# A new order of the parts of a lightning-attention and expert block on one NeuronCore

## The chip, the cores and the metric

The kernel runs on one core of one Trainium2 chip. The metric is the device time of one execution in microseconds. The engines are TensorE (PE, with its weight loads shown as PEld), VectorE (DVE), ScalarE (ACT), GpSimd (POOL) and SyncE (SP, which issues most of the transfers). Each engine works through its own list of instructions in the order in which they were written, and waits in front of an instruction until the semaphores that it names have reached their values.

## The reference

The input `x` has 8 batches of 256 tokens by 256 features, in float32.

```
x = x + attn(layernorm(x));   x = x + ffn(layernorm(x))

attn: q, k, v = silu(x Wq), silu(x Wk), silu(x Wv), 16 heads of 16 features
      causal linear attention with a decay per head, in chunks of 128 tokens:
        scores = (q k^T) * D;  o = scores v + (q S) * q_decay
        S = chunk_decay * S + (k * k_decay)^T v
      o = o * sigmoid((x Wg1) Wg2)
      o = o * rsqrt(mean over the 16 features of a head (o^2) + eps) * norm_w
      return o Wo
ffn:  route = sigmoid(x router_w), 8 experts, the best one takes the token
      h = silu(x gate_w[e]) * (x up_w[e]);  out = (h down_w[e]) * route of the best
```

## The kernel before, in words

The work has two stages. The first goes over the 8 batches, called pairs here (two chunks of 128 tokens each): LN1, the four projections (each in three passes of high and low parts), the scores, the weighting with values, the gate, the root of the heads' mean square, the output projection, LN2, the router's logits, the choice of an expert and the token's place among that expert's rows. Each pair's finished rows are scattered to a buffer in DRAM, sorted by expert (`sorted_rows`). The second stage goes over 23 slots of 128 sorted rows and runs the expert network on each. The change touches only the first stage.

Every engine has a loop over `n` with a list of parts, and each part is called with its own pair: `part(n + 1)` prepares the next pair, `part(n - 1)` finishes the pair before. This list is the order of that engine; nothing plans it at run time. The parts that matter here:

- VectorE: `apply_decay(n, t, c)` (L665) multiplies the scores by the decay mask, `gate(n)` (L683) makes the gated output, `mean_square(n)` (L689) writes `hmean`, the mean square of the heads, `normalise` (L694) applies the root, `residual` (L701) adds the input and writes the row, `choose` (L713) picks the expert in six small instructions and ends with `mask`, `place` (L734) turns the ranks into row numbers (`prod`, `seen`, `posf`, `pos`). `ln1_stats` (L595) takes the mean and variance of the input rows.
- ScalarE: `square(n)` (L488) squares the gated output, `spread_roots` (L493) spreads a head's root over its 16 features, `sum_squares` and `logits_tanh` (L498, L505) belong to LN2 and the router, `q_out`, `k_out`, `g_out`, `v_out` take the projections out of PSUM, `ln1_rows` applies LN1.
- TensorE: `x_turn`, `k_turn` and `root_turn` (L846, L898, L955) are transposes, `q_proj`, `k_proj`, `g_proj`, `v_proj` the projections, `scores` and `pv` the attention, `head_sums` (L944) the mean square over each head from the squares, `attn_out` (L963) the output projection, `ranks` (L974) the count of earlier tokens with the same expert.
- GpSimd: `head_root(n)` (L370) raises `hmean` to the power -1/2, `ln1_root` and `ln2_root` do the same for two numbers a row, `q_decayed` multiplies the queries by their decay, `token_numbers` writes the row's token number, `sort(n)` (L393) issues the two scatters of a pair's rows.
- SyncE: `load_x` (L233) loads a pair's input and waits for the residuals of the pair three before it; the expert weights follow it in the same queue.

The chain that a pair's root goes through is: `gate` (VectorE), `square` (ScalarE), `head_sums` (TensorE), `mean_square` (VectorE), `head_root` (GpSimd), `spread_roots` (ScalarE), `root_turn` (TensorE), `normalise` (VectorE), `attn_out` (TensorE). In GpSimd's list `head_root(n)` is the last part of a round, after `sort(n - 1)`:

```
for n in range(NP + 2):
    token_numbers(n - 1); ln2_root(n - 1); ln1_root(n + 2)
    sort(n - 1); q_decayed(n + 1); head_root(n)
```

PSUM is used by name: `XT` holds the turned input, the q projection, the heads' sums and the ranks in turn, `AO1` the turned roots and the second half of the output projection, `SB[0]` to `SB[3]` the scores and the k, g and v projections.

Of the kernel before, what the change touches and what calls it, by code (L numbers as in the profile page):

```python
# [5 lines left out]
ALU = mybir.AluOpType  # L6
# [28 lines left out]
def lightning_block(nc, x, log_decay, wq, wk, wv, wo, wg1, wg2, norm_w, router_w, gate_w, up_w, down_w, out):  # L35
# [25 lines left out]
    with ExitStack() as ctx:  # L61
# [220 lines left out]
        def _(pool):  # L282
# [152 lines left out]
        def _(act):  # L435
# [105 lines left out]
            for n in range(NP + 2):  # L541
                if n + 1 < NP:
                    xT_out(n + 1)
                if 0 <= n - 1 < NP:
                    spread_roots(n - 1)
                if n + 1 < NP:
                    q_out(n + 1)
                if 0 <= n - 1 < NP:
                    sum_squares(n - 1)
                if n + 2 < NP:  # L550
                    ln1_rows(n + 2)
                if 0 <= n - 1 < NP:
                    logits_tanh(n - 1)
                if n + 1 < NP:
                    k_out(n + 1)
                    g_out(n + 1)
                if n < NP:
                    square(n)
                if n + 1 < NP:
                    v_out(n + 1)  # L560
# [30 lines left out]
        def _(dve):  # L591
# [142 lines left out]
            def place(p):  # L734
                reached(dve, "rank_ps", p + 1)
                nc.vector.tensor_tensor(prod[:], XT[:, 64:64 + 2 * E].rearrange("p (t e) -> p t e", t=2), mask[:], ALU.mult).then_inc(sem("prod"), 1)
# [21 lines left out]
            for n in range(NP + 2):  # L758
                if n < NP:
                    keys_decayed(n)  # L760
                    apply_decay(n, 0, 0)
                    apply_decay(n, 0, 1)
                if n < NP:
                    state_out(n)
                if n + 1 < NP:
# [3 lines left out]
                if n < NP:  # L769
                    apply_decay(n, 1, 0)  # L770
                    apply_decay(n, 1, 1)
                if 0 <= n - 1 < NP:
                    residual(n - 1, 0)
                    residual(n - 1, 1)
                if n < NP:
                    gate(n)
                if n + 2 < NP:
                    ln1_stats(n + 2)
                if n < NP:
                    mean_square(n)  # L780
                if 0 <= n - 1 < NP:
                    choose(n - 1)
                    place(n - 1)
# [53 lines left out]
        def _(pe):  # L837
# [8 lines left out]
            def x_turn(p):  # L846
                reached(pe, "xn", p + 1)
                reached(pe, "prod", p - 2)
# [24 lines left out]
            def k_proj(p):  # L873
                reached(pe, "probs", 4 * p)
                if p == 0:
                    pe.wait_ge(sem("x_low"), 1)
                turned(SB[0], WK, lambda: None).then_inc(sem("k_ps"), 1)

            def g_proj(p):
                if p == 0:  # L880
# [4 lines left out]
            def v_proj(p):  # L885
                if p == 0:
# [20 lines left out]
            def scores(p, t):  # L907
                if t == 0:
                    reached(pe, "q_out", p + 1)
                    reached(pe, "v", 2 * p + 2)  # L910
# [103 lines left out]
            for n in range(NP + 2):  # L1014
                if n < NP:
                    k_turn(n)
                    scores(n, 0)
                if n + 1 < NP:
                    x_turn(n + 1)
                if n < NP:  # L1020
                    state_product(n)
                if n < NP:
                    pv(n, 0, 0)
                    scores(n, 1)
                if 0 <= n - 1 < NP:
                    if n == 1:
                        pe.wait_ge(sem("w_or"), 1)
                    root_turn(n - 1)
                if n < NP:
                    pv(n, 0, 1)  # L1030
                if n + 1 < NP:
                    q_proj(n + 1)
                if n < NP:
                    pv(n, 1, 0)
                if 0 <= n - 1 < NP:
                    attn_out(n - 1, 0)
                    attn_out(n - 1, 1)
                if n < NP:
                    pv(n, 1, 1)
                if n + 1 < NP:  # L1040
                    k_proj(n + 1)
                    g_proj(n + 1)
                if n < NP:
                    head_sums(n)
                if n + 1 < NP:
                    v_proj(n + 1)
# [79 lines left out]
```

## Time and profile before

| | us |
|---|---|
| median of three runs | 430.54 (429.90 to 431.66) |
| the profiled execution, its own time | 429.93 |
| its span, first to last instruction | 427.8 |
| PE busy | 312.8 (73% of the span) |
| DVE busy | 132.4 (31%) |
| ACT busy | 113.9 (27%) |
| POOL busy | 122.3 (29%) |
| mean granted TensorE clock | 0.839 of full speed |

The share of an engine is its mean over both stages. The first stage lasts to about 270 us, the expert stage from about 280 us to the end. An instruction of the profile carries its line number in the kernel, the tile that it writes and those that it reads, and, in brackets, how long its engine stood idle before it and what ended that. A granted clock of 1.00 is 2.4 GHz on TensorE, 0.50 is 1.2 GHz.

### The profile page before, as it was taken

The numbers are of one execution on the slowest core, as the hardware profiler recorded it, in microseconds if no ns is written. First come the engines' busy times: TensorE is split into PE (matmuls) and PEld (weight loads), VectorE is DVE, ScalarE is ACT, GpSimd is POOL, SyncE is SP. The second block draws the span as 40 slices with busy tenths as digits, with TensorE's granted clock in tenths as the row PEclk, the third lists the DMA queues.
The fourth block names the chain that finished last, engine by engine and source line by source line (L and its number), as shares of the span: only waits on it lengthen the run. The fifth ranks groups of instructions, "written<-read, shape, count | busy, mean of one in ns | idle before, by whom it ended". The sixth has DMA issues, their size and how long they took to land.

```text
span 427.8 us, 6423 instructions
## 1 busy us (share of the span) xinstructions
PE 312.8 (73%) x1984; PEld 224.4 (52%) x1985; DVE 132.4 (31%) x350; ACT 113.9 (27%) x265; POOL 122.3 (29%) x162
## 2 busy tenths in 40 slices
PE   3786987468568666765975514079999999999991
PEld 1665766357456555663763402036656666556561
DVE  4533353324224324323433303202212222212220
ACT  4533132041141231231220101013332233332330
POOL 7412522623424326127135070100111111111011
PEclk9989796697697688678787655579999999999997
DMA  8304031041050052303100000401111110111100
GB/s 244 104 14 149 2 131 55 14 163 36 0 171 30 0 172 68 108 1 120 55 25 3 0 26 2 142 26 25 49 44 40 38 42 31 41 50 38 47 10 0
DMA packets 19126, 24.76 MB, mean 58 GB/s; under 512 B 2783, under 2 KB 13952, under 8 KB 19104
## 3 DMA queue, kind: packets, MB, share of 16 engines
q1 hardware_dynamic: 15184, 18.91, 13.8%
q0 software_dynamic: 1952, 4.44, 3.1%
q10 hardware_dynamic: 1968, 1.12, 0.9%
q8 instruction: 13, 0.21, 0.2%
q14 instruction: 9, 0.07, 0.1%
HBM read 18.93 MB, written 6.45 MB: 59 GB/s over the span
## 4 chain that ended last, share of the span: by engine, by line
PE 60%; POOL 15%; issue 8%; ACT 6%; DVE 5%; DMA 2%; SPq 1%; POOLq 0%; ACTq 0%; DVEq 0%
PE S L1075 10%; PE AO L1099 9%; PE S L1083 9%; POOL hroot L373 9%; PE S L843 6%; PE AO L971 5%; PE XT L843 4%; PE OT L939 4%; PE XT L951 3%; PE S L1091 2%; POOL sorted_rows L397 2%; PE AO L960 2%; ACT xn L448 1%; PE XT L1067 1%; PE S L916 1%
## 5 line engine op out<-in xcount | busy, mean ns | idle before, releaser
L424 POOL DMA_INDIRECT out<-kT,tok_u x23 | 22.6, 984 | 130.6 <-DVE kT L831 130.6
L1075 PE MATMUL S<-w_exp,ogT 128*128 x92 | 46.0, 624 | 2.9 <-issue 1.6
L824 DVE SCALAR_TENSOR_TENSOR probs<-S,vx,probs 128x512 f32<-128x512 f32 x23 | 17.3, 751 | 93.6 <-PE S L1083 93.6
L1099 PE MATMUL AO<-w_exp,qb 128*128 x184 | 43.9, 382 | 1.6 <-ACT qb L586 1.6
L373 POOL TENSOR_TENSOR hroot<-hmean,neg_half 128x32 f32<-128x32 f32 x8 | 43.8, 5469 | 4.0 <-DVE hmean L692 4.0
L1083 PE MATMUL S<-w_exp,ogT 128*128 x92 | 43.3, 593 | 0.0
L671 DVE TENSOR_TENSOR probs<-S,decay 128x1024 f32<-128x1024 f32 x32 | 37.6, 1218 | 9.5 <-PE S L916 9.5
L960 PE MATMUL AO<-ident,sqT 128*128 128x128 f32 x32 | 8.5, 417 | 40.3 <-ACT sqT L495 40.3
L1099 PEld LDWEIGHTS AO<-w_exp,qb 128*128 128x128 f32 x184 | 33.2, 190 | 6.0 <-issue 2.5
L397 POOL DMA_INDIRECT sorted_rows<-pay,pos x16 | 16.5, 1034 | 64.8 <-DVE pos L742 62.4
L586 ACT ACTIVATE qb<-S 128x512 f32<-128x512 f32 x23 | 13.7, 597 | 79.8 <-PE S L1091 79.8
L951 PE MATMUL XT<-head_mean,sqT 128*128 128x16 f32 x64 | 13.9, 357 | 26.4 <-ACT sqT L491 26.4
L960 PEld LDWEIGHTS AO<-ident,sqT 128*128 128x128 f32 x32 | 5.4, 207 | 43.1 <-ACT sqT L495 42.8
L951 PEld LDWEIGHTS XT<-head_mean,sqT 128*128 128x128 f32 x64 | 13.1, 304 | 28.1 <-ACT sqT L491 28.1
L939 PE MATMUL OT<-probs,vx 128*32 128x128 f32 x512 | 24.2, 315 | 3.4 <-DVE probs L671 3.4
L1075 PEld LDWEIGHTS S<-w_exp,ogT 128*128 128x128 f32 x92 | 16.5, 195 | 18.6 <-issue 17.4
L916 PE MATMUL S<-qb,kT 32*128 32x256 f32 x256 | 21.0, 448 | 3.0 <-DVE probs L671 2.8
L1083 PEld LDWEIGHTS S<-w_exp,ogT 128*128 128x128 f32 x92 | 15.9, 192 | 12.0 <-issue 12.0
L388 POOL TENSOR_SCALAR ve<-ss 128x2 f32<-128x2 f32 x8 | 1.5, 191 | 70.8 <-ACT ld_exp L503 70.8
L698 DVE TENSOR_TENSOR onT<-ogT,AO 128x512 f32<-128x512 f32 x8 | 5.5, 688 | 50.9 <-PE AO L960 50.9
L971 PE MATMUL AO<-w_o,onT 128*128 128x265 f32 x64 | 20.2, 467 | 0.8 <-DVE onT L698 0.8
L495 ACT ACTIVATE sqT<-hroot 128x512 f32<-128x512 f32 x8 | 5.0, 628 | 56.5 <-POOL hroot L373 56.5
(172 smaller groups left out, 544.9 us busy)
## 6 DMA issues: line engine op xcount, KB each, us to landing
w_exp<-in_L_ffn_gate_w SPq DMA_DIRECT2D x8, 512.0 KB, 3.7
w_exp<-in_L_ffn_up_w SPq DMA_DIRECT2D x8, 512.0 KB, 5.1
w_exp<-in_L_ffn_down_w SPq DMA_DIRECT2D x8, 512.0 KB, 6.3
vx<-sorted_rows SPq DMA_DIRECT2D x23, 134.0 KB, 2.1
xin<-in_L_attn_x SPq DMA_DIRECT2D x8, 256.0 KB, 2.9
sorted_rows<-pad_row ACTq DMA_DIRECT2D x4, 134.0 KB, 2.7
sorted_rows<-pad_row SPq DMA_DIRECT2D x4, 134.0 KB, 3.1
out<-kT,tok_u POOLq DMA_INDIRECT x23, 2.4
```

The lines of the kernel that those rows point to most:

```text
L373: nc.gpsimd.tensor_tensor(hroot[:], hmean[:], neg_half[:].rearrange("p (t h) -> p t h", t=2), ALU.pow).then_inc(sem("hroot"), 1)
L397: pool.indirect_dma_start(out=sorted_rows, out_offset=bass.IndirectOffsetOnAxis(ap=pos[p % 2][:, t:t + 1], axis=0), in_=pay[p % 2][:, t, : ...
L424: pool.indirect_dma_start(out=out_rows, out_offset=bass.IndirectOffsetOnAxis(ap=tok_u[s.half][:, 0:1], axis=0), in_=yo[s.half], in_offset= ...
L671: nc.vector.tensor_tensor(probs[t][:, c, :, :].rearrange("p (j a) s -> p j (a s)", a=2), S[:, :].rearrange("p (j x) -> p j x", j=4)[:, :, ...
L843: ins = nc.tensor.matmul(dst, lhs, rhs, start=(i == 0), stop=(i == len(pairs) - 1))
L916: ins = nc.tensor.matmul(SB[j][:, c * 2 * P:(c + 1) * 2 * P], kT[p % 2][r, c, t * P:(t + 1) * P], qb[p % 2][r, :, c, t * P:(t + 1) * P], s ...
L939: ins = nc.tensor.matmul(OT[32 * j:32 * j + 32, cols], vx[p % 2][:, t, c * QS + j, a, :], probs[t][:, c, 2 * j + a, :], start=(a == 0 and ...
L951: ins = nc.tensor.matmul(XT[:, t * H:(t + 1) * H], sqT[:, c, t * P:(t + 1) * P], head_mean[:, c, :], start=(c == 0), stop=(c == KC - 1))
L971: ins = nc.tensor.matmul(o[:, 0:AW], onT[:, c, t * P:(t + 1) * P], w_o[:, c, :], start=(c == 0), stop=(c == KC - 1))
L1075: ins = nc.tensor.matmul(SB[0], xsT[s.half][:, c, :], w_exp[:, bass.ds(w + c * F, F)], start=(c == 0), stop=(c == KC - 1))
L1083: ins = nc.tensor.matmul(SB[1], xsT[s.half][:, c, :], w_exp[:, bass.ds(w + (KC + c) * F, F)], start=(c == 0), stop=(c == KC - 1))
L1099: ins = nc.tensor.matmul(AO0[:, 0:D], hT[s.half][:, c, :], w_exp[:, bass.ds(w + GU + c * D, D)], start=(c == 0), stop=(c == FC - 1))
```

## The change

The four loops over `n` get another order, and run from -1 to `NP + 2` with a condition on each part. On GpSimd `head_root(n)` goes ahead of `ln1_root` and `sort(n - 1)`, `q_decayed` to the front, and `ln1_root` and `token_numbers` run for a pair one later than before. On ScalarE `square(n)` follows `q_out`, ahead of the g, v and k evacuations, of LN1's rows and the tanh, and `spread_roots(n)` is the last part of its own round instead of the second of the next. On VectorE `ln1_stats` comes first, `place` goes into the round after next, behind `keys_decayed`, and `gate` stands ahead of the residuals. On TensorE `root_turn` moves ahead of the second half of the scores, both `pv` of the second half ahead of the output projection, and the projections run as g, then the heads' sums, then v and k, before `ranks`. The ranks move from the bank `XT` to the columns 480 to 495 of `AO1`, so `x_turn` and `ranks` lose a wait and `root_turn` waits for `prod` instead of `x1`. Some waits are added: the projections for `x_low` and `probs`, `scores` for `kT` and `gT`, `sort` for the token numbers.

```diff
 # GpSimd
             def sort(p):
                 reached(pool, "pos", p + 1)
+                reached(pool, "tok_in", p + 1)
...
-            for n in range(NP + 2):
-                if n - 1 >= 0 and n - 1 < NP:
-                    token_numbers(n - 1)
+            for n in range(-1, NP + 3):
+                if 1 <= n + 1 < NP:
+                    q_decayed(n + 1)
+                if 0 <= n < NP:
+                    token_numbers(n)
+                if 0 <= n - 1 < NP:
                     ln2_root(n - 1)
-                if n + 2 < NP:
-                    ln1_root(n + 2)
-                if n - 1 >= 0 and n - 1 < NP:
+                if 0 <= n < NP:
+                    head_root(n)
+                if 2 <= n + 3 < NP:
+                    ln1_root(n + 3)
+                if 0 <= n - 1 < NP:
                     sort(n - 1)
-                if n + 1 < NP:
-                    q_decayed(n + 1)
-                if n < NP:
-                    head_root(n)
 # ScalarE, the new order
+                    xT_out(n + 1), q_out(n + 1)
+                    square(n)
+                    sum_squares(n - 1)
+                    g_out(n + 1)
+                    logits_tanh(n - 1)
+                    v_out(n + 1)
+                    ln1_rows(n + 2)
+                    k_out(n + 1)
+                    spread_roots(n)
 # VectorE, the new order
+                    ln1_stats(n + 2)
+                    keys_decayed(n)
+                    place(n - 2)
+                    apply_decay(n, 0, 0), apply_decay(n, 0, 1)
+                    x_low(n + 1)
+                    normalise(n - 1)
+                    state_out(n), apply_decay(n, 1, 0), apply_decay(n, 1, 1), gate(n)
+                    residual(n - 1, 0), residual(n - 1, 1)
+                    mean_square(n)
+                    choose(n - 1)
 # TensorE
             def x_turn(p):
                 reached(pe, "xn", p + 1)
-                reached(pe, "prod", p - 2)
...
             def root_turn(p):
                 reached(pe, "rootx", p + 1)
-                reached(pe, "x1", 2 * p)
+                reached(pe, "prod", p)
...
             def ranks(p):
-                reached(pe, "hmean", min(p + 2, NP))
-                R = XT[:, 64:64 + 2 * E]
+                R = AO1[:, 480:480 + 2 * E]
...
 # TensorE, the new order
+                    k_turn(n), scores(n, 0)
+                    x_turn(n + 1)
+                    state_product(n), pv(n, 0, 0)
+                    root_turn(n - 1)
+                    scores(n, 1), pv(n, 0, 1)
+                    q_proj(n + 1)
+                    pv(n, 1, 0), pv(n, 1, 1)
+                    attn_out(n - 1, 0), attn_out(n - 1, 1)
+                    g_proj(n + 1)
+                    head_sums(n)
+                    v_proj(n + 1), k_proj(n + 1)
+                    ranks(n - 1)
```

## Rows read from the trace of the kernel before

**Rows 1.** Chain of waits, pair 4: start us, us, what it was.
```profile
134.98 0.96 POOL sorted_rows L397
...
136.71 5.43 POOL hroot L373
```

**Rows 2.** List of waits: engine, line, releaser, us in total, times, longest.
```profile
PE AO L960 <- ACT sqT L495: 40.3, 7, 10.0
...
PE XT L951 <- ACT sqT L491: 26.4, 8, 3.8
```

**Rows 3.** Timeline of one pair: start us, us, instruction, idle before it.
```profile
129.22 0.19 DVE L692 TENSOR_SCALAR hmean<-XT 128x32 f32<-128x32 f32 x1 [7.05 <-PE XT L951]
...
130.36 0.17 DVE L732 TENSOR_TENSOR mask<-cand,cmax 128x16 bf16<-128x16 f32 x1
...
151.17 0.69 DVE L686 SCALAR_TENSOR_TENSOR ogT<-gT,OT 128x512 f32<-128x512 f32 x1 [0.21 <-PE OT L939]
...
157.31 0.62 ACT L491 ACTIVATE sqT<-ogT 128x512 f32<-128x512 f32 x1
```

**Rows 4.** Timeline, TensorE in the first two pairs.
```profile
26.27 0.41 PE L904 MATMUL AO<-ident,kT 128*128 128x128 f32 x2
...
47.82 1.23 PE L916 MATMUL S<-qb,kT 32*128 32x256 f32 x16 [0.21 <-ACT xw L486]
...
50.48 0.64 PE L939 MATMUL OT<-probs,vx 128*32 128x128 f32 x16 [0.40 <-DVE probs L671]
...
51.52 1.15 PE L916 MATMUL S<-qb,kT 32*128 32x256 f32 x16 [0.40 <-DVE probs L671]
...
52.59 0.66 PE L960 MATMUL AO<-ident,sqT 128*128 128x128 f32 x4
...
53.76 0.50 PE L843 MATMUL XT<-xT,w_hi 128*128 128x256 f32 x2
...
55.28 0.38 PE L935 MATMUL OT<-qd,state 128*128 128x128 f32 x2
...
56.17 2.06 PE L971 MATMUL AO<-w_o,onT 128*128 128x265 f32 x8
```

**Rows 5.** Chain of waits, pair 6: two projections and the heads' sums.
```profile
212.52 3.06 PE S L843 x24
...
216.76 1.06 PE XT L951 x8
```

**Rows 6.** Chain of waits: gate of pair 0, root_turn of pairs 6 and 7.
```profile
35.99 0.69 DVE ogT L686
...
230.63 1.13 PE AO L960 x4
...
255.43 1.13 PE AO L960 x4
```

**Rows 7.** Timeline at the start; then lines L351 and L373 (ns min/median/max).
```profile
5.77 2.29 DVE L747 TENSOR_TENSOR decay<-dist,ld_row 128x2048 f32<-128x2048 f32 x1 [0.86 <-DMA ld_row<-in_L_attn_log_decay]
6.87 1.24 POOL L351 TENSOR_SCALAR ve<-mv 128x2 f32<-128x2 f32 x1
...
8.30 0.95 POOL L354 TENSOR_TENSOR rs<-ve,neg_half 128x2 f32<-128x2 f32 x1 [0.18 <-POOL ve L351]
8.70 1.23 DVE L593 TENSOR_TENSOR w_lo<-w_exp,w_hi 128x1024 fp32r<-128x1024 f32 x1
...
L351 POOL TENSOR_SCALAR ve<-mv x8: 187/192/1241, 6.9 to 183.8; 128x2 f32<-128x2 f32 x8
...
L373 POOL TENSOR_TENSOR hroot<-hmean,neg_half x8: 5449/5468/5482, 44.7 to 249.2; 128x32 f32<-128x32 f32 x8
```

**Rows 8.** Busy time by window: window, length, busy by engine, granted clock, DMA share.
```profile
65.91:70.40 4.49, 4.49 (x20) 4.41 (x20) 1.14 (x7) 0.45 (x2) 0.00 (x0) 0.50 0.02 6
...
114.60:145.30 30.70, 20.98 (x184) 17.42 (x184) 11.20 (x29) 7.64 (x20) 10.99 (x13) 0.78 0.22 70
```

**Rows 9.** Loads of the input rows: us from issue to landing.
```profile
DMA to landing us min/median/max: 2.7/2.9/8.8
```

More of the change, by code:

```diff
@@ L540, in _ @@
             nc.scalar.activation(w_o[:, :, D:D + E], AO1[:, 0:KC * E].rearrange("p (c e) -> p c e", c=KC), ACT.Copy).then_inc(sem("w_or"), 1)
[L541 to L542 removed]
+            for n in range(-1, NP + 3):
+                if 1 <= n + 1 < NP:
                     xT_out(n + 1)
[L544 to L546 removed]
                     q_out(n + 1)
+                if 0 <= n < NP:
+                    square(n)
                 if 0 <= n - 1 < NP:
                     sum_squares(n - 1)
[L550 to L551 removed]
+                if 1 <= n + 1 < NP:
+                    g_out(n + 1)
                 if 0 <= n - 1 < NP:
                     logits_tanh(n - 1)
[L554 to L560 removed]
+                if 1 <= n + 1 < NP:
+                    v_out(n + 1)
+                if 2 <= n + 2 < NP:
+                    ln1_rows(n + 2)
+                if 1 <= n + 1 < NP:
+                    k_out(n + 1)
+                if 0 <= n < NP:
+                    spread_roots(n)
             act.wait_ge(sem("pad"), 2)
@@ L735, in place @@
                 reached(dve, "rank_ps", p + 1)
-                nc.vector.tensor_tensor(prod[:], XT[:, 64:64 + 2 * E].rearrange("p (t e) -> p t e", t=2), mask[:], ALU.mult).then_inc(sem("prod"), 1)
+                nc.vector.tensor_tensor(prod[:], AO1[:, 480:480 + 2 * E].rearrange("p (t e) -> p t e", t=2), mask[:], ALU.mult).then_inc(sem("prod"), 1)
                 nc.vector.tensor_tensor(seen[:], seen[:], mask[:], ALU.add).then_inc(sem("seen"), 1)
@@ L757, in _ @@
             mean_constants()
-            for n in range(NP + 2):
-                if n < NP:
+            for n in range(-1, NP + 3):
+                if 2 <= n + 2 < NP:
+                    ln1_stats(n + 2)
+                if 0 <= n < NP:
                     keys_decayed(n)
+                if 0 <= n - 2 < NP:
+                    place(n - 2)
+                if 0 <= n < NP:
                     apply_decay(n, 0, 0)
                     apply_decay(n, 0, 1)
-                if n < NP:
-                    state_out(n)
-                if n + 1 < NP:
+                if 1 <= n + 1 < NP:
                     x_low(n + 1)
@@ L768, in _ @@
                     normalise(n - 1)
-                if n < NP:
+                if 0 <= n < NP:
+                    state_out(n)
                     apply_decay(n, 1, 0)
                     apply_decay(n, 1, 1)
+                    gate(n)
                 if 0 <= n - 1 < NP:
@@ L774, in _ @@
                     residual(n - 1, 1)
[L775 to L779, printed above, removed]
+                if 0 <= n < NP:
                     mean_square(n)
@@ L873, in k_proj @@
             def k_proj(p):
+                reached(pe, "x_low", p + 1)
                 reached(pe, "probs", 4 * p)
-                if p == 0:
-                    pe.wait_ge(sem("x_low"), 1)
                 turned(SB[0], WK, lambda: None).then_inc(sem("k_ps"), 1)
             def g_proj(p):
+                reached(pe, "x_low", p + 1)
+                reached(pe, "probs", 4 * p)
                 if p == 0:
@@ L885, in v_proj @@
             def v_proj(p):
+                reached(pe, "x_low", p + 1)
+                reached(pe, "probs", 4 * p)
                 if p == 0:
@@ L909, in scores @@
                     reached(pe, "q_out", p + 1)
+                    reached(pe, "kT", p + 1)
+                    reached(pe, "gT", p + 1)
                     reached(pe, "v", 2 * p + 2)
@@ L1012, in _ @@
             ins.then_inc(sem("w_or_ps"), 1)
-            for n in range(NP + 2):
-                if n < NP:
+            for n in range(-1, NP + 3):
+                if 0 <= n < NP:
                     k_turn(n)
                     scores(n, 0)
-                if n + 1 < NP:
+                if 1 <= n + 1 < NP:
                     x_turn(n + 1)
-                if n < NP:
+                if 0 <= n < NP:
                     state_product(n)
-                if n < NP:
                     pv(n, 0, 0)
+                if 0 <= n - 1 < NP:
+                    root_turn(n - 1)
+                if 0 <= n < NP:
                     scores(n, 1)
[L1025 to L1029, printed above, removed]
                     pv(n, 0, 1)
-                if n + 1 < NP:
+                if 1 <= n + 1 < NP:
                     q_proj(n + 1)
-                if n < NP:
+                if 0 <= n < NP:
                     pv(n, 1, 0)
+                    pv(n, 1, 1)
                 if 0 <= n - 1 < NP:
```

13 lines of the change are left out of this document (4 added, 9 removed).

## Prediction

> **What bounds the kernel now.** I read the page first, then the chain of waits, the list of waits, the timeline of one pair, and the start and end of the eight pairs. TensorE holds the largest share of the chain, but over half of that is the expert stage after 280 us, which the change doesn't touch. In the stage of the eight pairs the chain shows the same steps in each pair: a row scatter, then the heads' root (5.43 us on GpSimd), then TensorE's turning of the spread roots [rows 1]. The root's input, hmean, was ready at 129.41 us, yet the root starts at 136.7, since `sort`, which needs the ranks, stands ahead of it in GpSimd's queue [rows 1, 3]. TensorE pays twice: 40.3 us in all before `root_turn` and 26.4 us before `head_sums` [rows 2]. The second has the same kind of cause on ScalarE: `gate` is done at 151.86, but its square starts at 157.31, behind LN1's rows, the tanh, and the evacuations of k and g [rows 3]. After each such idle stretch TensorE is granted 0.50, that is 1.2 GHz, for the next 4.5 us [rows 8].
>
> A frame for the sum: `root_turn` of pair 0 starts at 52.59, of pair 6 at 230.63, of pair 7 at 255.43 [rows 4, 6]. So the span of 427.8 us is 52.59 + 6 periods of 29.67 + 24.80 + a tail of 172.37; 2.13 us lie outside it (429.93).
>
> **Part by part.** *Start.* Pair 0 runs as before up to `gate`, which ends at 36.68 [rows 6]. Now the square follows at once (0.62, [rows 3]), then `head_sums` (1.06, [rows 5]), hmean (0.19), root (5.47), spread (0.63): 44.7. TensorE meanwhile does v (1.53) and k, evacuates k behind v and LN1's rows (about 42), then k_turn, scores to the first pv (0.41 + 2.66, [rows 4]) and pv: `root_turn(0)` at about 45.7, 6.9 earlier. `hmean` is no longer held by anything, nor is `sort` on this path.
>
> *A period without stalls.* I count from r, the start of a `root_turn`, by distances between starts at 2.4 GHz [rows 4]: scores of the second half r+0.6, pv r+1.7, q r+2.24, pv of the second half r+3.76 and r+4.65, attention output r+5.54 (2.06, less 0.15 that its neighbours overlap), g r+7.44 (half of 3.06, [rows 5]), head sums r+8.9 to r+9.95, v r+9.8, k r+11.3 to r+12.8, ranks 0.15, k_turn 0.4, scores to pv 2.66, pv 0.6, next `root_turn`. Work alone: 16.6 (0.4 of waiting between pv and scores goes, as `root_turn` now stands there). The wait that comes is for kT: its evacuation stands behind v and LN1's rows, and k is now TensorE's last product, 0.7. So TensorE needs 17.3; I take 17.5. Other engines stay under it: VectorE is busy 11.2 us a pair, ScalarE 7.6, GpSimd 11.0 [rows 8]; `gate` at r+5.6 to 6.3, its square to r+7.0, ahead of `head_sums`. GpSimd: the residual of the second half ends at r+8.2, its sum of squares r+8.9, `ln2_root` 1.3 with its latency, so the root starts at r+10.3 and its spread ends at r+16.4, before TensorE comes back at 17.3. The two scatters, about 1 us each [rows 1], now run after the root, beside scores; behind them in GpSimd's queue waits `q_decayed`, whose result is wanted some 20 us later: nothing. The added waits (`x_low`, `probs`, `gT`, `tok_in`) are met before their instruction is reached; uncovered, each would cost what its producer is late. The ranks' other bank takes away two waits and adds `prod` before `root_turn`, done at about r+14.6 in the next pair: nothing while that holds.
>
> *What meets the root in its new place.* `ln2_root` also releases the tanh and with it `choose`, at r+10.8, half a microsecond after the root began. Its `best`, `cand` and `mask` read two SBUF operands. The trace of before shows that such an instruction and a GpSimd one exclude each other: `ve` took 1.24 us where its median is 0.19, ending 0.05 after VectorE's product `decay` (two SBUF operands, begun 1.1 earlier) [rows 7]. In all eight roots of before VectorE ran nothing of the kind beside them (its products there have one operand in PSUM), and they took 5.45 to 5.48 [rows 7]; the case after, GpSimd first, isn't shown for a long instruction. Bounds: VectorE waits for nothing (`w_lo` started at 8.70 inside `rs`, which has two elements a row and ended at 9.25 [rows 7]), or for the whole 5.47. I take the whole: in the nearest long row, `ve`, the late one waited to the end of the early one, and the root streams 32 elements a row against 2. Then choose's six instructions (1.2, [rows 3]) end at M = r + 10.3 + 5.47 + 1.2 = r+17.0. TensorE stands at `ranks` from r+12.8, in front of k_turn, scores and everything that follows: 4.2 us of idle. Then ranks to the next `root_turn`, 3.8 at 2.4 GHz; it comes after an idle stretch as long as those of before, so at 0.50 for its first 4.5 us; part of it is waiting for VectorE, which the clock doesn't stretch: plus 1.2 (bounds 0 and 3.8). Period 22.0.
>
> The Trainium skill's page "SBUF — State Buffer", section "Who interferes with whom", says that VectorE with two SBUF inputs and a GpSimd instruction that reads SBUF use one shared read interface, and that whoever issues first keeps it for the whole instruction. It speaks against this order; by it the period is the 22.0 above, without it 17.5. The trace agrees for VectorE first; no run here shows GpSimd first.
>
> *Last pairs and tail.* From pair 6's `root_turn` to pair 7's there are no projections: root 9.7 after r, 5.47, spread 0.7, and 1.0 more because `root_turn(7)` needs `prod` of pair 6, whose mask is held as above: 16.9 against 24.80. The tail, from `root_turn(7)` on, keeps its order: 172.37.
>
> *Sum.* 45.7 + 6 x 22.0 + 16.9 + 172.4 = 367.0, and 2.1 outside: **369 us**, against 429.93 of the profiled run: 6.9 + 46.0 + 7.9 = 60.8 less. The median of the runs, 430.54, is 0.6 above that run; I leave the forecast at 369.
>
> **Rivals.**
> A. *VectorE isn't held by the root* (or for a moment only). Then `choose` ends at r+12, before TensorE wants ranks, the period is 17.5, pair 7 comes after 15.9: 45.7 + 105 + 15.9 + 172.4 + 2.1 = 341. For it: `w_lo` inside `rs`; against it: `ve` [rows 7].
> B. *Held, and the clock costs more.* The 4.2 us of idle in each pair keeps 1.2 GHz through the second scores and q as well, 3 us more a period: 387. For it: before, each idle stretch of that kind was followed by such a stretch. Against it: with two such idle stretches a pair the mean granted clock over a whole period was still 0.78 [rows 8].
> C. *Slower.* `ln1_stats` moves to the head of VectorE's pair, in front of `keys_decayed`, but the load of its rows is issued only when the residual two pairs earlier is done, at about r+8.35. In the forecast it is reached at r+17.0; each microsecond of landing beyond 8.7 lengthens all six periods. The change is slower when the period passes 32.1 (29.67 plus a sixth of the 14.8 gained at start and end), a landing of 18.8 us. At 20 us: period 33.3, 437. The loads took 2.7 to 8.8, median 2.9 [rows 9], so it has little for it.
> That the order isn't what it says (the root still waits for the residuals, as `ln2_root` stands ahead of it) is in the sum: both are ready within 0.2 us of each other; were the sums of squares 2 us later, A would give 353 at most.
>
> **Numbers.** Forecast 0.56, A 0.28 (0.05 of it the late sums), B 0.13, C 0.03. The forecast's own range is 358 to 379 (the clock's bounds, 0 to 2.6 of them a period, and a hold two microseconds shorter). Range 339 to 382: it takes in A, and leaves out B's larger part and C. A difference under 0.5%, 2.2 us, is no change that a measurement can tell: 0.01. Faster 0.96, slower 0.03.
>
> **What would show it.** In the changed trace: the root starts within 0.3 us after hmean or `ln2_root`; `head_sums` no longer waits for the square; the periods between `root_turn`s are even. If the forecast is right, one of choose's instructions (`route` or `best`) ends with the root or its wait stands before it, and TensorE's largest wait is `ranks` for the mask, about 4 us a pair. If A, choose runs in 1.2 us inside the root and the granted clock is near 1.00 over the stage. If B, 0.50 covers over a third of it. If C, VectorE's largest wait is `ln1_stats` for the load. I'd be wrong altogether if the period stayed near 30.

## The result, and the profile after

The changed kernel takes 338.70 us (median of three runs, 338.38 to 339.33) against 430.54 before: a ratio of 0.7866, 95% interval 0.7835 to 0.7898. The forecast was 369.0, rival A 341. The profiled execution took 339.33, with a span of 337.2 and a mean granted clock of 0.944 (before 427.8 and 0.839).

The chain of waits of the changed kernel has the frame again (start us, us, engine, tile, line): `root_turn` of pairs 0, 6 and 7, which answer to [rows 4, 6].

```profile
46.76 0.58 PE AO L966 x4
...
149.44 0.59 PE AO L966 x4
...
164.86 1.13 PE AO L966 x4
```

From the first to the second are six periods of 17.11 us; before they were 29.67. The chain leaves out of an instruction what the one before it overlaps; in the timeline, from which the start 52.59 of before is taken [rows 4], the first two stand at 46.69 and 149.37. So the gain in the span is 5.9 at the start, 6 x 12.56 in the periods, 9.3 from pair 6 to pair 7 and nothing in the tail: 90.6.

One pair in the timeline of the changed kernel, from the gate to the next `root_turn` (start us, us, instruction, in brackets the idle time before it). It answers to [rows 1, 3].

```profile
86.70 0.69 DVE L688 SCALAR_TENSOR_TENSOR ogT<-gT,OT 128x512 f32<-128x512 f32 x1 [1.58 <-PE OT L945]
87.42 0.63 ACT L493 ACTIVATE sqT<-ogT 128x512 f32<-128x512 f32 x1 [1.00 <-DVE ogT L688]
...
89.88 0.96 PE L957 MATMUL XT<-head_mean,sqT 128*128 128x16 f32 x8
90.88 0.19 DVE L694 TENSOR_SCALAR hmean<-XT 128x32 f32<-128x32 f32 x1 [1.60 <-PE XT L957]
91.15 5.44 POOL L373 TENSOR_TENSOR hroot<-hmean,neg_half 128x32 f32<-128x32 f32 x1
...
91.69 0.17 DVE L719 TENSOR_SCALAR route<-th 128x16 f32<-128x16 f32 x1 [0.62 <-ACT th L511]
...
92.73 0.17 DVE L734 TENSOR_TENSOR mask<-cand,cmax 128x16 bf16<-128x16 f32 x1
93.66 0.18 PE L984 MATMUL AO<-mask,upper 128*128 128x16 bf16 x1
...
98.03 0.66 PE L966 MATMUL AO<-ident,sqT 128*128 128x128 f32 x4
```

The square follows the gate at once; the root starts 0.08 us after `hmean` ends, where it had waited 7 us. (In pair 5 it starts 0.66 us after, in the last pair 1.48; in the other six 0.08 or 0.09.) And `choose` of the pair before, from `route` to `mask`, runs inside the root in 1.2 us: `mask` ends at 92.90, 0.76 before TensorE comes to `ranks`. It ran so inside seven of the eight roots; the first root, at 39.82, has no `choose` beside it, and the last `choose`, at 173.46, no root. Neither side grew in any pair, as the lines of root, `best` and `mask` show (ns min/median/max, first and last start):

```profile
L373 POOL TENSOR_TENSOR hroot<-hmean,neg_half x8: 5422/5433/5467, 39.8 to 158.7; 128x32 f32<-128x32 f32 x8
...
L724 DVE TENSOR_TENSOR best<-route,pay x8: 174/174/177, 57.9 to 173.9; 128x16 f32<-128x16 f32 x8
...
L734 DVE TENSOR_TENSOR mask<-cand,cmax x8: 174/176/178, 58.5 to 174.5; 128x16 bf16<-128x16 f32 x8
```

The largest waits of TensorE in the pairs, in the list of waits of the changed kernel (us in total, times, longest), answer to [rows 2]:

```profile
PE AO L984 <- DVE mask L734: 7.9, 2, 4.3
PE AO L908 <- ACT kT L473: 4.2, 7, 0.7
...
PE AO L966 <- ACT sqT L497: 4.0, 1, 4.0
```

The 40.3 before `root_turn` are now 4.0, once, in the last pair, which has nothing else for TensorE to do; the 26.4 before `head_sums` are gone. The waits for `mask` are two, in the last pairs, so in the periods there is none. What is left in a period is the wait for kT, 0.6, and one of 0.4 in front of the first `pv`, which waits for the scores times the decay mask (`probs`). The windows of one period (length, busy time of PE, PEld, DVE, ACT, POOL, granted clock, DMA share, GB/s) answer to [rows 8]:

```profile
97.00:114.11 17.11, 16.12 (x183) 13.47 (x182) 11.10 (x29) 7.86 (x21) 11.00 (x13) 1.00 0.37 123
```

TensorE is busy for 16.1 of 17.1 us, at 2.4 GHz throughout; before it was busy for 21 of 30.7, with a clock of 0.78. A choose of 1.2 us inside the root and a clock near 1.00 are the two signs that the prediction gave for rival A.

The gain is not all waiting. The line of busy time on the profile's page, first before, then after:

```profile
PE 312.8 (73%) x1984; PEld 224.4 (52%) x1985; DVE 132.4 (31%) x350; ACT 113.9 (27%) x265; POOL 122.3 (29%) x162
...
PE 280.0 (83%) x1984; PEld 197.6 (59%) x1985; DVE 132.2 (39%) x350; ACT 115.4 (34%) x265; POOL 123.9 (37%) x162
```

The same 1984 instructions of TensorE take 32.8 us less, with the mean granted clock at 0.944 instead of 0.839. So over a third of the 90.6 us is TensorE's work itself, parts of which had run at 1.2 GHz behind the waits [rows 8]; the rest is idle time that is gone.

### The profile page after: what moved, and what is told of

Read it like the earlier page. It is cut to its first block, busy times and chain, and to the rows that moved or that the text cites. A ratio compares the mean times of both kernels' runs of the same rounds, so it can differ in the third digit from the quotient of the medians.

```text
span 337.2 us, 6450 instructions
## 1 busy us (share of the span) xinstructions
PE 280.0 (83%) x1984; PEld 197.6 (59%) x1985; DVE 132.2 (39%) x350; ACT 115.4 (34%) x265; POOL 123.9 (37%) x162
## 4 chain that ended last, share of the span: by engine, by line
PE 73%; ACT 6%; DVE 5%; DMA 5%; issue 5%; POOL 3%; SPq 1%; POOLq 0%; ACTq 0%; DVEq 0%
PE S L1076 13%; PE S L1084 12%; PE AO L1100 12%; PE S L845 7%; PE S L922 6%; PE OT L945 5%; PE AO L977 5%; PE XT L845 4%; DVE probs L673 3%; PE S L1092 3%; ACT xn L450 2%; DMA sorted_rows<-pay,pos 2%; DMA ld_row<-in_L_attn_log_decay 2%; PE XT L1068 2%; POOL hroot L373 2%
## 5 line engine op out<-in xcount | busy, mean ns | idle before, releaser
L373 POOL TENSOR_TENSOR hroot<-hmean,neg_half 128x32 f32<-128x32 f32 x8 | 43.5, 5436 | 1.8 <-DVE hmean L694 1.7
L1076 PEld LDWEIGHTS S<-w_exp,ogT 128*128 128x128 f32 x92 | 16.4, 195 | 18.7 <-issue 17.6
L945 PE MATMUL OT<-probs,vx 128*32 128x128 f32 x512 | 20.6, 278 | 3.6 <-DVE probs L673 3.6
L833 DVE SCALAR_TENSOR_TENSOR kT<-AO,few,xn 128x256 f32<-128x256 f32 x23 | 11.1, 484 | 26.2 <-PE AO L1100 26.2
L466 ACT ACTIVATE qb<-XT,parity 128x512 f32<-128x512 f32 x16 | 10.1, 684 | 31.7 <-PE XT L845 31.7
L922 PE MATMUL S<-qb,kT 32*128 32x256 f32 x256 | 19.3, 417 | 0.5 <-DVE probs L673 0.5
L1068 PEld LDWEIGHTS XT<-ident,vx 128*128 128x128 f32 x46 | 6.5, 143 | 22.5 <-issue 22.5
L977 PE MATMUL AO<-w_o,onT 128*128 128x265 f32 x64 | 18.0, 428 | 0.8 <-DVE onT L700 0.8
L1092 PEld LDWEIGHTS S<-ident,probs 128*128 128x128 f32 x92 | 11.5, 141 | 11.7 <-issue 11.6
L1068 PE MATMUL XT<-ident,vx 128*128 128x128 f32 x46 | 9.1, 280 | 10.8 <-DMA vx<-sorted_rows 10.8
L945 PEld LDWEIGHTS OT<-probs,vx 128*32 128x32 f32 x512 | 12.2, 109 | 9.7 <-issue 7.0
L578 ACT ACTIVATE probs<-S,vx 128x512 f32<-128x512 f32 x23 | 15.7, 682 | 5.0 <-PE S L1076 5.0
```

The costliest lines, as they stand in the source:

```text
L373: nc.gpsimd.tensor_tensor(hroot[:], hmean[:], neg_half[:].rearrange("p (t h) -> p t h", t=2), ALU.pow).then_inc(sem("hroot"), 1)
L922: ins = nc.tensor.matmul(SB[j][:, c * 2 * P:(c + 1) * 2 * P], kT[p % 2][r, c, t * P:(t + 1) * P], qb[p % 2][r, :, c, t * P:(t + 1) * P], s ...
L945: ins = nc.tensor.matmul(OT[32 * j:32 * j + 32, cols], vx[p % 2][:, t, c * QS + j, a, :], probs[t][:, c, 2 * j + a, :], start=(a == 0 and ...
L977: ins = nc.tensor.matmul(o[:, 0:AW], onT[:, c, t * P:(t + 1) * P], w_o[:, c, :], start=(c == 0), stop=(c == KC - 1))
L1068: ins = nc.tensor.transpose(XT[:, c * P:(c + 1) * P], xs[s.half][:, c * P:(c + 1) * P], ident[:])
L1076: ins = nc.tensor.matmul(SB[0], xsT[s.half][:, c, :], w_exp[:, bass.ds(w + c * F, F)], start=(c == 0), stop=(c == KC - 1))
```

## Experiments: does the root hold VectorE?

**Pairs of instructions side by side (p_probe).** Behind the last store of the changed kernel GpSimd starts a root or a product, VectorE half a microsecond later one instruction; then the other way round; then each alone.

```diff
+ GpSimd:  hroot = hmean ** neg_half   (128x32), or w_exp * w_exp (128x1024)
+ VectorE: w_exp * w_exp (16, then 512 columns), copy (512), AO1 * w_exp (512),
+          0.5 * w_exp + 0.5 (16); each once beside either one
+ then VectorE first: w_exp * w_exp (2048), GpSimd behind it
```

> The changed kernel with twelve small trials behind its last store, each GpSimd instruction against one VectorE instruction; what precedes them is unchanged. In the first ten GpSimd starts first and VectorE about 0.5 us later: the heads' root (128x32, 5.4 us) and a product of 128x1024 read from two SBUF operands, each against a VectorE product of 16 columns, one of 512 columns (both two SBUF operands), a copy of 512 columns, a product with one PSUM operand, and a tensor_scalar of 16. In the last two VectorE starts first with 2048 columns from two SBUF operands (2.29 us). Theory N (an instruction on GpSimd that began earlier does not keep VectorE waiting): all ten VectorE instructions take what they take alone, 0.17 or 0.69 us. Theory L (held while GpSimd still reads: long streams hold, the root does not): free beside the root, held by 1 us or more beside the product. Theory S (only VectorE's size matters, small ones slip through): 16 columns free in both, 512 columns held in both. By all three the root behind VectorE's 2048 columns is stretched by up to 2 us, as the GpSimd instruction of the start was by 1.05.

Timeline of this kernel behind its last store: the root with a product of 16 columns, the long product with the same, the root and the long product with 512 columns, VectorE first, and VectorE alone.

```profile
334.16 5.46 POOL L442 TENSOR_TENSOR hroot<-hmean,neg_half 128x32 f32<-128x32 f32 x1
334.66 0.18 DVE L867 TENSOR_TENSOR w_exp<-w_exp 128x16 f32<-128x16 f32 x1
...
340.25 2.33 POOL L445 TENSOR_TENSOR w_exp<-w_exp 128x1024 f32<-128x1024 f32 x1
340.76 1.86 DVE L867 TENSOR_TENSOR w_exp<-w_exp 128x16 f32<-128x16 f32 x1
...
343.58 5.42 POOL L442 TENSOR_TENSOR hroot<-hmean,neg_half 128x32 f32<-128x32 f32 x1
344.08 0.69 DVE L870 TENSOR_TENSOR w_exp<-w_exp 128x512 f32<-128x512 f32 x1
...
349.63 2.33 POOL L445 TENSOR_TENSOR w_exp<-w_exp 128x1024 f32<-128x1024 f32 x1
350.13 2.38 DVE L870 TENSOR_TENSOR w_exp<-w_exp 128x512 f32<-128x512 f32 x1
...
380.57 2.27 DVE L898 TENSOR_TENSOR w_exp<-w_exp 128x2048 f32<-128x2048 f32 x1
380.78 7.34 POOL L442 TENSOR_TENSOR hroot<-hmean,neg_half 128x32 f32<-128x32 f32 x1 [1.09 <-DVE cnt L897]
...
401.94 0.18 DVE L867 TENSOR_TENSOR w_exp<-w_exp 128x16 f32<-128x16 f32 x1 [7.95 <-POOL w_exp L445]
402.15 0.69 DVE L870 TENSOR_TENSOR w_exp<-w_exp 128x512 f32<-128x512 f32 x1
```

Beside the root VectorE's products take what they take alone, 0.18 and 0.69. Beside the long product the small one takes 1.86 and ends with it (342.62 and 342.58), and the large one takes 2.38. So the hold exists with GpSimd first, but the root doesn't exert it, as theory L had said (only the product with one operand in PSUM, 0.69 beside either, wasn't held where L had it held). With VectorE first both of GpSimd's instructions are held: the root takes 7.34 instead of 5.42, the long product 4.25 instead of 2.33. That is what `ve` had shown at the start of the kernel before [rows 7], and it was no evidence for the other direction.

**A longer root, and other streams (p2_probe).** Is the root of 32 elements only too small? Here a power of 256 elements a row stands beside twelve products or copies of 512 columns; then a scaling of GpSimd (one operand read) and a fill (none) beside one of each.

```diff
+ GpSimd:  k_decay ** k_decay (128x256), twice; 0.5 * w_exp (128x1024), twice;
+          fill of 2048 columns, twice
+ VectorE: beside the powers 12 products, 12 copies of 512 columns; beside the
+          others one product, one copy
```

> The changed kernel with six small trials behind its last store, GpSimd first: a power of 128x256 (eight times the root's columns, some 40 us) beside a chain of twelve VectorE products of 512 columns, then of twelve copies; a GpSimd product by a constant (one SBUF operand, 1024 columns) beside one VectorE product and beside one copy; a GpSimd fill of 2048 columns (no operand read) beside the same two. Theory P (a power computes so long per column that it hardly reads; VectorE gets in whenever it does not): the products keep 0.69 us and the copies 0.43 all along. Theory Q (the root was free only because its 32 columns are read at once at the start): beside 256 columns the first products are held by several us, the later ones free. By both, the constant product holds VectorE to its end (1 us or more), and the fill holds the copy but not the product.

Timeline of this kernel, behind its last store:

```profile
332.71 41.16 POOL L437 TENSOR_TENSOR kd<-k_decay 128x256 f32<-128x256 f32 x1
...
333.21 8.69 DVE L863 TENSOR_TENSOR w_exp<-w_exp 128x512 f32<-128x512 f32 x12
...
416.26 2.79 POOL L440 TENSOR_SCALAR w_exp<-w_exp 128x1024 f32<-128x1024 f32 x1
...
416.75 1.09 DVE L863 TENSOR_TENSOR w_exp<-w_exp 128x512 f32<-128x512 f32 x1
```

The twelve products need 8.69 us, 0.72 each from start to start, inside a power of 41.16: it holds them no more than the small one, and the twelve copies need 5.50, 0.46 each; theory P had said so. The power takes 0.16 us for each element of a row. The scaling held VectorE's product for 0.4 us only (1.09 against 0.69), not to its end, which neither theory had; the fill left the product alone (0.69) and held the copy (1.55 against 0.43).

The Trainium skill's page "SBUF — State Buffer", section "Who interferes with whom", gives the shared interface to whoever issues first, for the whole instruction. The runs agree for streams of two operands in both orders, for a VectorE product with one operand in PSUM (0.69 beside the long product, not held) and for the fill, which the section lets pass for products; with VectorE first they agree for the power too (7.34). They differ for the power and the scaling with GpSimd first, and there the measurement decides.

**A stream where the root stands (r_stream).** Had the root been such a stream, would the forecast's sum have come out?

```diff
-   hroot = hmean ** -0.5                       # 128x32, 5.43 us
+   long_row = long_row * long_row              # 128x2400
+   hroot = 0.5 * hmean + 1.0
```

> The changed kernel with one instruction of GpSimd replaced: where the root (a power of 32 elements a row, 5.43 us) stood, a product of two rows of 2400 elements in SBUF that should take about the same time (2.33 us for 1024 elements, so about 5.4), and behind it a scaling of hmean in the root's stead (left out: the power itself, so the gated rows are scaled otherwise; the last expert's weights are loaded some microseconds later). Theory L (a long stream on GpSimd holds VectorE's two-operand instructions to its end; the root doesn't): in place, choose is now held as the prediction had said of the root: best, cand or mask ends with the stream or within 1.5 us behind it, TensorE waits about 4 us a pair at ranks for the mask, with a clock under 0.9 over a period, the period between two root turns is 21 to 22.5 where the changed kernel has 17.11, and the time is 360 to 375 us: the prediction's sum was right but for the instruction that it was about. Rival S (in place VectorE's instructions of 16 elements slip between, or come before the stream begins): period at most 18, time under 347.

This kernel leaves out the power, so its rows carry other numbers, and it loads the last expert's weights later. 358.90 us, ratio 0.8353 (0.8330 to 0.8376). The stream was shorter than meant, 4.19 us. One pair of its timeline, then the window of that pair:

```profile
66.75 0.66 PE L977 MATMUL AO<-ident,sqT 128*128 128x128 f32 x4
...
77.13 4.19 POOL L381 TENSOR_TENSOR w_exp<-w_exp 128x2400 f32<-128x2400 f32 x1
...
77.54 3.80 DVE L730 TENSOR_SCALAR route<-th 128x16 f32<-128x16 f32 x1 [0.62 <-ACT th L522]
...
82.21 0.17 DVE L745 TENSOR_TENSOR mask<-cand,cmax 128x16 bf16<-128x16 f32 x1
82.44 0.19 PE L995 MATMUL AO<-mask,upper 128*128 128x16 bf16 x1 [2.78 <-DVE mask L745]
...
87.27 0.66 PE L977 MATMUL AO<-ident,sqT 128*128 128x128 f32 x4
...
66.75:87.27 20.52, 17.66 (x187) 14.33 (x183) 14.66 (x29) 7.96 (x20) 10.05 (x15) 0.92 0.30 104
```

`route`, 0.17 us in the changed kernel, now takes 3.80 and ends with the stream, TensorE waits 2.8 us at `ranks` in each period (28.0 in eight pairs, with 7.0 and 4.3 in the last two), and the period is 20.5. So the mechanism of the forecast does act at that place, for a stream. The clock's term is there too: from `ranks` to the next `root_turn` TensorE takes 4.8 us, where the changed kernel takes 4.4, of which 0.6 are its wait for kT; so about 1.0 comes on top of the wait, and the forecast had added 1.2. By the forecast's own steps a hold of 4.19 in place of 5.47 gives 2.9 of idle and a period of 20.7. The shorter stream explains why time and period lie under the ranges expected; the granted clock over the period, 0.92, also missed the 0.9 that was named as its upper bound.

## Experiments: where the gain comes from

**Two edits of the kernel before, alone and together.** c_root_first moves only `head_root(n)` ahead of `sort(n - 1)`; d_square_early moves only `square(n)` behind `q_out(n + 1)`; e_both does both.

```diff
 # c_root_first: GpSimd
     ln1_root(n + 2)
+    head_root(n)
     sort(n - 1)
     q_decayed(n + 1)
-    head_root(n)
 # d_square_early: ScalarE
     q_out(n + 1)
+    square(n)
     sum_squares(n - 1)
...
-    square(n)
```

> The kernel before with one part of the change: the heads' root ahead of the row scatters on GpSimd, every other engine in the old order. Theory (the idle of 5.1 us before root_turn came from the scatters in front of the root): the root starts right after hmean, 7 us earlier, that idle and most of the 1.2 GHz stretch behind it go, the period falls from 29.7 to about 23.5, time about 390 us. Rival (the orders of the four engines only pay together): under 10 us less than before, since another wait takes its place.

> The kernel before with another single part: the square right behind q's evacuation on ScalarE, every other engine in the old order. Theory (3.8 us of TensorE idle before head_sums and the 1.2 GHz stretch behind it, about 2 us, go): period about 24.5, time about 398 us. Rival (the root behind the scatters stays the longest path, so head_sums coming earlier is taken back in front of root_turn): 420 us or more.

> The kernel before with both parts: root ahead of the scatters and the square early, TensorE and VectorE in the old order, ranks in the old bank. Theory that these two are most of the change: period about 19, time about 355 us, the changed kernel (339) being better by what TensorE's and VectorE's new order adds. Rival (TensorE's and VectorE's order carries half of it): 375 us or more.

Measured: 382.07 (ratio 0.8895, 0.8835 to 0.8955), 406.81 (0.9471, 0.9353 to 0.9590) and 360.26 (0.8388, 0.8330 to 0.8445). Against 429.44 before on the same chip the moves are worth 47.4 and 22.6, together 69.2: they add up within 1 us, each in its own place. c_root_first came out 8 us faster than expected, d_square_early between its theory (398) and its rival (420), and e_both 5 us slower than its theory. The lists of waits say which place; first c_root_first, where the wait before `head_sums` stays and the one before `root_turn` has shrunk to 4.8:

```profile
PE XT L951 <- ACT sqT L491: 26.7, 8, 3.8
...
PE AO L960 <- ACT sqT L495: 4.8, 1, 4.8
```

In d_square_early it is the other way round (1.5 us are left before `head_sums`), and the wait for the mask, 5.8 before, has grown:

```profile
PE AO L960 <- ACT sqT L495: 41.0, 7, 10.0
PE XT L979 <- DVE mask L732: 23.1, 8, 4.3
```

The waits alone don't make these gains. c_root_first takes 35.5 us of waiting before `root_turn` away and gains 47.4: TensorE's busy time fell by another 13.0. In d_square_early the waits that went and the one that grew leave about 7 us; the busy time fell by 14.6. In both the mean granted clock rose, from 0.839 to 0.887 and 0.884.

In e_both the mask is what is left, 23.1 in eight pairs: the tanh stands behind LN1's rows on ScalarE, and TensorE, now early, stands at `ranks`. Its periods are 20.7 to 21.7, not 17.1, and 17.2 only in the last, in which no LN1 rows are left to make.

**LN1's rows out of the tanh's way (i_three).** e_both, with `ln1_rows(n + 2)` behind `v_out(n + 1)`.

```diff
     sum_squares(n - 1)
-    ln1_rows(n + 2)
     logits_tanh(n - 1)
...
     v_out(n + 1)
+    ln1_rows(n + 2)
```

> The kernel before with three moves: root ahead of the scatters, square behind q's evacuation, and LN1's rows of the pair after next behind v's evacuation instead of ahead of the tanh. TensorE's and VectorE's lists, the ranks' bank and the other waits as before. Theory (the 3.1 us at ranks that are left with two moves come from the tanh standing behind LN1's rows): they go, with the 1.2 GHz stretch behind them, period about 17.5, time 340 us, so the rest of the change is worth nothing. Rival (TensorE's and VectorE's new order carries the rest of 21 us): 352 us or more.

347.56 us (0.8092, 0.8066 to 0.8118), between the two expectations. The mask's wait fell from 23.1 to 8.2, of which the changed kernel has 7.9 too, in its last pairs. In five of the six periods 1.14 us before `root_turn` are left. The timeline shows why: LN1's root begins first, and the heads' root comes 1.7 us after `hmean` (95.03 to 95.22).

```profile
94.97 0.19 POOL L351 TENSOR_SCALAR ve<-mv 128x2 f32<-128x2 f32 x1
95.03 0.19 DVE L692 TENSOR_SCALAR hmean<-XT 128x32 f32<-128x32 f32 x1 [2.14 <-PE XT L951]
...
96.94 5.45 POOL L373 TENSOR_TENSOR hroot<-hmean,neg_half 128x32 f32<-128x32 f32 x1
```

**The root ahead of LN1's root too (j_four).**

```diff
-    ln1_root(n + 2)
     head_root(n)
+    ln1_root(n + 2)
     sort(n - 1)
```

> The kernel before with four moves: the three of i_three (root ahead of the scatters, square ahead of the tanh, LN1's rows behind v's evacuation) and the root also ahead of ln1_root in GpSimd's queue. i_three left 1.14 us a pair in which TensorE waited for the square of the roots, since the root began 1.7 us behind hmean. Theory: this fourth move takes that wait away and the period falls from 18.5 to 17.2 to 17.5, the time to 338 to 341 us, so the four moves are the whole gain of the change and the rest of its new order (gate, ln1_stats, place, scores, k last, the other bank) is worth nothing. Rival: the rest is worth something of its own, period at least 18.0 and time at least 344.

381.76 us (0.8898, 0.8874 to 0.8922): 34 us slower than i_three, where 7 to 10 less were expected. The theory missed it, and the rival's "344 or more" holds in number only, since its reason was another. The timeline:

```profile
111.69 5.43 POOL L373 TENSOR_TENSOR hroot<-hmean,neg_half 128x32 f32<-128x32 f32 x1 [0.41 <-DVE hmean L692]
...
117.21 0.19 POOL L351 TENSOR_SCALAR ve<-mv 128x2 f32<-128x2 f32 x1
...
119.11 1.09 ACT L448 ACTIVATE xn<-xin,xw,rs 128x256 f32<-128x256 f32 x2 [5.65 <-POOL xw L360]
...
120.26 1.11 PE L854 MATMUL XT<-ident,xn 128*128 128x128 f32 x4 [5.50 <-ACT xn L448]
```

LN1's root, two microseconds of work, now stands behind 5.43 us of root, and its rows are wanted by the very next `x_turn`: TensorE waits 5.5 us a pair. In the changed kernel it has the same place behind the root, but for a pair later, `ln1_root(n + 3)`.

**LN1 a pair earlier (k_five), then the queries' decay ahead of the root (l_six).**

```diff
 # k_five, from j_four: GpSimd, then VectorE
     head_root(n)
-    ln1_root(n + 2)
+    ln1_root(n + 3)
...
+    ln1_stats(n + 2)
     keys_decayed(n)
...
-    ln1_stats(n + 2)
     mean_square(n)
 # l_six, from k_five: GpSimd
+    q_decayed(n + 1)
     token_numbers(n - 1)
...
     sort(n - 1)
-    q_decayed(n + 1)
```

> The kernel j_four with LN1 a pair earlier: ln1_stats(n+2) at the head of VectorE's pair, ln1_root(n+3) behind the root instead of ln1_root(n+2). j_four was slow (381.8 us, period 23.9), since LN1's root, 5.5 us later behind the heads' root, made the rows of the very next x_turn late: TensorE waited 5.5 us a pair for them. Theory: with LN1 a pair earlier that wait goes, and the wait of 1.14 us a pair for the spread root, left in i_three, stays away: period 17.2 to 17.5, 338 to 342 us, so these five moves make the whole of the change's gain, and k last, gate, place, the second scores and the other bank make none. Rival: some of those are worth time of their own: period 18.0 or more, 344 us or more.

> The kernel k_five with q_decayed(n+1) at the head of GpSimd's pair instead of at its end. In k_five the wait for the spread root and the wait for LN1's rows were gone, but TensorE waited 1.3 us a pair for q_decayed, which had come to stand behind the root, LN1's root and the scatters; the periods were 18.9 to 19.6, and 17.18 in the one pair after the last LN1 root. Theory: what the order gains is that nothing wanted in the same pair stands behind the root in GpSimd's queue; with q_decayed ahead of it the wait goes, period 17.2 to 17.6, 338 to 342 us, and the rest of the change's order (k last, gate, place, second scores, bank) makes no gain. Rival: q_decayed isn't the cause, the period stays at 18.5 or more and the time at 346 or more.

k_five: 348.48 us (0.8103, 0.8065 to 0.8141), no better than i_three, and so again at the rival's number. Both named waits were gone, but its list of waits had a new one, for the next part behind the root:

```profile
PE OT L936 <- POOL qd L368: 6.5, 5, 1.6
```

l_six, without it: 342.33 us (0.7967, 0.7945 to 0.7988), 0.3 over the range expected, with periods of 17.6 to 18.0 and 17.2 in the last two. TensorE's waits for what VectorE makes are left, among others:

```profile
PE XT L980 <- DVE mask L733: 8.4, 8, 4.3
...
PE S L917 <- DVE probs L672: 2.8, 7, 0.4
```

The first is the wait of the last two pairs, 7.9 of it in the changed kernel too. The second is the 0.4 us between `pv` and the second scores, which the prediction saw go with `root_turn`'s new place; in the changed kernel it isn't among the list's first nine. So of the change's 92 us some 87 (429.76 before on the same chip, less 342.33) are the order around the root and the square, on three engines, and about 4 the rest (the k projection last, `gate`, `place`, the second scores), which I didn't take apart.

**The bank (f_ranks_xt) and the wait for kT (h_k_first).** The changed kernel with the ranks in `XT` again and its two waits; and with k projected and evacuated ahead of v.

```diff
 # f_ranks_xt: x_turn, then ranks
+    reached(pe, "prod", p - 2)
...
+    reached(pe, "hmean", min(p + 2, NP))
-    R = AO1[:, 480:480 + 2 * E]
+    R = XT[:, 64:64 + 2 * E]
 # h_k_first: TensorE, then ScalarE
+    k_proj(n + 1)
     v_proj(n + 1)
-    k_proj(n + 1)
...
+    k_out(n + 1)
     v_out(n + 1)
     ln1_rows(n + 2)
-    k_out(n + 1)
```

> The changed kernel with the ranks in the old bank, with the two waits that this needs. Theory (the other bank only takes away waits that are met before they are reached): the same time as the changed kernel, 339 us within 1. Rival (the turn of the next input waits for the ranks' product in front of everything): 0.5 us or more a pair, 343 us.

> The changed kernel with k's projection and evacuation ahead of v's. Theory (0.6 us of TensorE idle a pair, waiting for k's evacuation, is hidden by v's projection, since k_turn can run while v is evacuated): period 16.6 instead of 17.1, time 336 us. Rival (scores wait for v's second evacuation as long): 339 us as before.

f_ranks_xt: 338.90 us (0.7894, 0.7872 to 0.7917), period 17.11: the other bank is worth nothing. h_k_first, on the same chip: 336.40 (336.26 to 337.37; 0.7843, 0.7818 to 0.7869), period 16.7, and the wait for kT is gone; a new one of 0.3 a pair, for v's evacuation, takes a part of it back. It beats both kernels, the changed one by 2.5 us if f_ranks_xt, whose runs lay between 338.85 and 338.97, stands for it.

## Why the prediction was wrong

**The step that failed** is "I take the whole": the hold of `choose` by the root, of which the bounds were nothing and 5.47 us. It was nothing: `best` and `mask`, which read two SBUF operands, took 0.17 to 0.18 us inside seven roots. With it went the 4.2 us of idle before `ranks` and the clock's 1.2 us behind it; the period was 17.11 instead of 22.0, and the 0.4 by which it also lies under rival A's 17.5 is TensorE's path sized a little long. Six periods make 29.3 of the 30.3 us between the forecast and the median. The forecast's own range of 358 to 379 doesn't come out of the terms that it names, either: a hold two microseconds shorter alone makes 357, with nothing for the clock as well 350, and 2.6 a period for the clock 377. That changes nothing in the outcome, as all of it takes a hold for granted.

**Why that bound was taken.** The prediction weighed two rows [rows 7]. `ve` was long, but showed VectorE first, and a scaling that waited. `w_lo` inside `rs` was short, but had GpSimd first and the same operation as the root, a power. I took the row nearest in length; the row nearest in kind had the answer. In it `w_lo` took 1.23 us, and it takes 1.23 in the changed kernel as well, where it begins ahead of GpSimd's instruction. So the trace of before did show GpSimd first, for a short power, though one sentence of the prediction says that no run does. That the root "streams 32 elements a row" was the slip: its 5.43 us are the power's own time of 0.16 us an element, and p2_probe shows twelve two-operand products at nearly their own pace inside it. That it reads rarely and so leaves the interface free fits both probes, but no run shows it; why a power doesn't hold VectorE stays open.

**What held**, by the prediction's own steps, with r at 80.92:

- Start: `root_turn(0)` at 46.7, predicted 45.7: one microsecond late.
- Square and head sums: gate at r+5.8, square done at r+7.1, `head_sums` r+9.0 to r+9.9 (5.6, 7.0, 8.9 to 9.95). Root from r+10.2, its spread done at r+16.3 (10.3, 16.4). `mask` at r+12.0, as rival A said, TensorE at `ranks` at r+12.7 (12.8).
- The wait for kT, 0.7 predicted, was 0.6, and h_k_first gives most of it back.
- Period without the hold 17.1 (17.5); pair 6 to pair 7 15.5 (15.9); tail 172.3 (172.4).
- The new bank and the added waits at nothing: f_ranks_xt bears out the bank; none of TensorE's added waits is among the first nine of its list.
- Rival A's 341 came within 2.3 us, partly because its errors offset each other: 1.0 late at the start, 2.3 less in the six periods, 0.4 less from pair 6 to pair 7.
- Rival B had no ground without the hold. Rival C neither: the loads took 2.6 to 9.5, median 2.9, and VectorE waits for one alone, at the start (3.8 us). The late sums inside A didn't come, but for 0.6 us in pair 5.

What the prediction didn't see is how much its forecast of the good case owed to the parts that it had costed at nothing. j_four and k_five show that the root ahead of LN1's root is a loss of 34 us or no gain unless LN1 runs a pair earlier and `q_decayed` ahead; the prediction named the latter as hidden ("wanted some 20 us later"), which is true of the changed order alone (there some 15 us lie between it and its use).

## What to carry to other kernels

When two engines may exclude each other, bound it by the row that is nearest in operation and in who comes first, not in length; if there is none, leave the two ends as two cases. When a long instruction is moved up an in-order queue, list everything that it now stands in front of and give each a pair more of lead in the same edit, else the wait only moves to the next part. A wait's length in the list says only roughly what its removal is worth: 35.5 us less of waiting for the root brought 47.4, as TensorE's clock came back with it, and the 26.4 for the square brought 22.6, as the wait for the mask grew. Here two such moves in different places added up.

## What the hardware showed that was not expected

- A power on GpSimd that began first leaves VectorE free (products of 16 and 512 columns take 0.18 and 0.69 us beside it, as alone, and twelve in a chain 0.72 each), though a product that VectorE began first delays the power by 1.9 us (7.34 against 5.42).
- A product of GpSimd over long rows holds even VectorE's instructions of 16 elements to its end (1.86 for 0.18), a scaling of one operand among them (1.85 for 0.17; 3.80 in place).
- GpSimd's own scaling of 1024 elements held a VectorE product for 0.4 us of its 2.8 only.
- The long product over one and the same row of 2400 elements took 4.19 us, 1.75 ns an element; over two different rows 2.33 us for 1024, 2.28 ns.
